# Turning the convolution's features in 32x32 blocks on VectorE, in a fused attention and feed-forward kernel

### Which function is being tuned?

```python
# x (64, 32, 512), cond (64, 128); float32 throughout
x = x + attn(cond_mix(x, cond))               # per-sample 32x32 channel mix, then causal attention, 32 heads
y = conv1d(x, w9, groups=4, padding=4)        # along the 512 features
y = y + (cond @ c_weight.T)[:, :, None] + bias[None, :, None]
# feed-forward on y (64, 32, 512):
base   = einsum('bsi,oi->bso', y, W_org)
q      = einsum('bi,ki->bk', y.mean(axis=1), Wq)
coeffs = softmax(einsum('bk,ek->be', q, lora_keys) / sqrt(128))     # 8 experts
h      = einsum('bsi,eir->bser', y, lora_down)
delta  = einsum('be,bser,ero->bso', coeffs, h, lora_up)
return x + base + delta
```

### Which lines change?

TensorE's transposes of y are gone: VectorE transposes each half of `tmp` in 32x32 blocks straight into the same PSUM bank (`y_transpose`), the first ahead of the softmax sum of block 3, with the low part of y behind it. After that the 128 partitions of y hold the features in another order, so `wd` and `worg` are loaded in four pieces by blocks of 32 partitions, and the four small matmuls of `experts` become sixteen of 32 rows. The context bias of the second half moves from VectorE to ScalarE, behind the first half of the next mix's bias. v's transposition and the mix of a later group move from the start of a period to the end of the one ahead, and in the tail ScalarE takes xph and y ahead of parts of the softmax. Cut to its core:

```diff
@@ -271,6 +272,12 @@
         def _(sp):
             sp.dma_start(start[:, 0:MLP_N], start_d[:, 0:MLP_N]).then_inc(mlp_in, 16)
             sp.dma_start(start[:, MLP_N:START_N], start_d[:, MLP_N:START_N]).then_inc(rest_in, 16)
+
+            def load_by_block(name):
+
+                rows = w_d[name].rearrange("(c l) (r n) -> r l c n", l=SEQ, r=PH)
+                for r in range(PH):
+                    sp.dma_start(raw[name][SEQ * r:SEQ * (r + 1)], rows[r]).then_inc(w_in[name][0], 16)
 
             def load_weight(name):
                 for k in range(2):
@@ -331,7 +338,7 @@
             sp.wait_ge(x_hi, 1)
             sp.wait_ge(x_lo, NQ)
             load_first_x(2)
-            load_weight("worg")
+            load_by_block("worg")
             sp.wait_ge(zeroed, 3)
             sp.wait_ge(kv_hi, 1)
             sp.wait_ge(kv_lo, 1)
@@ -339,7 +346,7 @@
                 src = 32 * (h % 4)
                 sp.dma_start(kdiag[HD * h:HD * (h + 1), :, h, :].bitcast(F32),
                              kv_hl[src:src + HD, :, :].bitcast(F32)).then_inc(k_spread, 16)
-            load_weight("wd")
+            load_by_block("wd")
             for q in range(NQ):
                 load_x1(0, q)
             load_weight("wu")
...
@@ -425,8 +432,10 @@
 
             def experts():
                 for t in range(PH):
-                    mm = pe.matmul(aux[:, 0, t * EXPERTS:(t + 1) * EXPERTS], kp("wq2")[:, t * P:(t + 1) * P],
-                                   kp("keysT"), start=True, stop=True)
+                    for r in range(PH):
+                        at = r * P + t * SEQ
+                        mm = pe.matmul(aux[SEQ * r:SEQ * (r + 1), 0, t * EXPERTS:(t + 1) * EXPERTS],
+                                       kp("wq2")[:, at:at + SEQ], kp("keysT"), start=True, stop=True)
                 mm.then_inc(expert_mm, 1)
 
             def agg():
@@ -534,12 +543,6 @@
                     mm = split_mm(ybank[q], wconv[:, HI, k, :], wconv[:, LO, k, :], xs[HI], xs[LO],
                                   k == 0, k == 2)
                 mm.then_inc(y_mm, 1)
-
-            def transpose_y(b, q):
-                pe.wait_ge(y_t[q], b + 1)
-                for m in range(4):
-                    mm = pe.transpose(ytbank[q][:, m * P:(m + 1) * P], tmp[:, q, m * P:(m + 1) * P], kp("ident"))
-                mm.then_inc(yt_mm, 1)
 
             def coef_scores(b):
...
@@ -639,9 +642,7 @@
                 queries(g + 1, 2)
                 pe.wait_ge(q_lo, 2 * (g + 1) + 1)
                 conv(b, 1)
-                transpose_y(b, 0)
                 queries(g + 1, 3)
-                transpose_y(b, 1)
                 if first:
                     split_ready("worg")
                 base(b, 0)
...
@@ -705,10 +704,7 @@
             lora_up(b, 0)
             conv(g, 0)
             conv(g, 1)
-            lora_up(b, 1, (0,))
-            transpose_y(g, 0)
-            transpose_y(g, 1)
-            lora_up(b, 1, (1,))
+            lora_up(b, 1)
             base(g, 0)
             base(g, 1)
             coef_scores(g)
...
@@ -781,16 +780,18 @@
                 copy(xphase[:, HI, 4 * q:4 * q + 4, 1:P + 1],
                      xin[:, q * DIM:(q + 1) * DIM].rearrange("p (b j) -> p b j", b=4)).then_inc(xph_hi, 1)
 
-            def y_context(b):
-
-                act.wait_ge(y_mm, NQ * b + 1)
+            def y_context(b, q):
+
+                act.wait_ge(y_mm, NQ * b + q + 1)
+                if q == 1 and not is_last(b):
+                    act.wait_ge(v_ready, b + 2)
                 for m in range(4):
-                    last = act.activation(tmp[:, 0, m * P:(m + 1) * P], ybank[0][:, m * P:(m + 1) * P], ACT.Identity,
-                                          bias=ctxb[:, bass.ds(b * GB + m, 1)])
-                last.then_inc(y_t[0], 1)
+                    last = act.activation(tmp[:, q, m * P:(m + 1) * P], ybank[q][:, m * P:(m + 1) * P], ACT.Identity,
+                                          bias=ctxb[:, bass.ds(b * GB + 4 * q + m, 1)])
+                last.then_inc(y_t[q], 1)
 
             def y_split(b, q):
-                act.wait_ge(yt_mm, NQ * b + q + 1)
+                act.wait_ge(y_tr, NQ * b + q + 1)
                 copy(y_part(HI, q), yt_view(q)).then_inc(y_hi, 1)
 
             def coef_exp(b):
@@ -830,15 +831,17 @@
                 xph_split(b, 1)
                 exp(g, 2)
                 exp(g, 3)
-                y_context(b)
+                y_context(b, 0)
                 if more:
                     act.wait_ge(c1_mm, NQ * (g + 3))
                 probs_split(g, 0)
                 y_split(b, 0)
+                if more:
+                    c1_bias(g + 2, 0)
+                y_context(b, 1)
                 probs_split(g, 1)
                 y_split(b, 1)
                 if more:
-                    c1_bias(g + 2, 0)
                     c1_bias(g + 2, 1)
                 q_split(g + 1, 1)
                 if more:
...
@@ -920,13 +923,14 @@
             o_split(b, 0)
             o_split(b, 1)
             exp(g, 0)
+            xph_split(b, 0)
             exp(g, 1)
-            xph_split(b, 0)
+            xph_split(b, 1)
             exp(g, 2)
-            xph_split(b, 1)
-            y_context(b)
+            y_context(b, 0)
+            y_split(b, 0)
+            y_context(b, 1)
             probs_split(g, 0)
-            y_split(b, 0)
             y_split(b, 1)
             exp(g, 3)
             probs_split(g, 1)
@@ -939,7 +943,8 @@
             h_split(b, 1)
             xph_split(g, 0)
             xph_split(g, 1)
-            y_context(g)
+            y_context(g, 0)
+            y_context(g, 1)
             y_split(g, 0)
             y_split(g, 1)
             coef_exp(g)
...
@@ -1048,8 +1053,8 @@
             split_weight("wo", 1)
             mix_diag(2)
 
-            def front_and_back(g, first=False, more=True):
-                if more:
+            def front_and_back(g, first=False, more=True, ahead=True):
+                if first:
                     mix_product(g + 2)
                 if not first:
                     v_spread(g)
@@ -1080,11 +1085,14 @@
                     split_weight("wd", 3)
                     for c in range(PH):
                         split_weight("wu", c)
+                if ahead:
+                    mix_product(g + 3)
 
             front_and_back(1, first=True)
-            with pool.Fori(2, GROUPS - 2) as g:
+            with pool.Fori(2, GROUPS - 3) as g:
                 front_and_back(g)
-            front_and_back(GROUPS - 2, more=False)
+            front_and_back(GROUPS - 3, ahead=False)
+            front_and_back(GROUPS - 2, more=False, ahead=False)
             g = GROUPS - 1
             v_spread(g)
...
@@ -1264,19 +1272,12 @@
                 dve.wait_ge(wo_mm, NQ * b + q + 1)
                 dve.tensor_tensor(x1_of(b)[:, q, :], attn_row(b, q), x1_of(b)[:, q, :], add).then_inc(x1_add, 1)
 
-            def y_context(b):
-
-                q = 1
-                dve.wait_ge(y_mm, NQ * b + q + 1)
-                if not is_last(b):
-                    dve.wait_ge(v_ready, b + 2)
-                dve.tensor_tensor(
-                    tmp[:, q, :].rearrange("p (b j) -> p b j", b=4), ybank[q].rearrange("p (b j) -> p b j", b=4),
-                    ctxb[:, bass.ds(b * GB + 4 * q, 4)].unsqueeze(2).to_broadcast((P, 4, P)), add)\
-                   .then_inc(y_t[q], 1)
+            def y_transpose(b, q):
+                dve.wait_ge(y_t[q], b + 1)
...
@@ -1380,10 +1381,8 @@
             split_weight("wo", 2)
             split_weight("wo", 3)
 
-            def front_and_back(g, first=False, more=True):
+            def front_and_back(g, first=False, more=True, ahead=True):
                 b = g - 1
-                if not first:
-                    v_transpose(g)
                 o_rest(b, 0)
                 o_rest(b, 1)
                 if first:
@@ -1398,8 +1397,6 @@
                     mix_reduce(g + 2, products)
                 else:
                     kv_rest(g + 1)
-                    if more:
-                        mix_reduce(g + 2, products)
                     attn_residual(b, 0)
                     attn_residual(b, 1)
                 s_shifted(g, 0, False)
@@ -1417,10 +1414,11 @@
                 s_total(g, 1)
                 s_transpose(g, 0, False)
                 s_total(g, 2)
+                y_transpose(b, 0)
                 s_transpose(g, 1, False)
-                y_context(b)
                 y_rest(b, 0)
                 s_total(g, 3)
+                y_transpose(b, 1)
                 y_rest(b, 1)
                 y_total(b, 0)
                 y_total(b, 1)
@@ -1444,19 +1442,25 @@
                 h_rest(b, 1)
                 if first:
                     probs_rest(g, 3)
+                dve.wait_ge(h_lo, 2 * (b + 1))
+                v_transpose(g + 1)
+                if ahead:
+                    mix_reduce(g + 3, products)
 
             front_and_back(1, first=True)
```

(42 more changed lines are left out.)

### Where does the old version spend its time?

How to read it: one execution, slowest core, us unless ns; L and a number is a source line. 1 busy time by engine, 2 the same in 40 slices (tenths; PEclk the granted TensorE clock), 3 DMA queues, 4 the chain that set the end, 5 groups by cost and what they waited for, 6 DMA issues and landing times.

```text
span 387.9 us, 6193 instructions
## 1 busy us (share of the span) xinstructions
PE 363.5 (94%) x2200; PEld 321.0 (83%) x2200; DVE 280.8 (72%) x495; ACT 149.6 (39%) x277; POOL 160.5 (41%) x140
## 2 busy tenths in 40 slices
PE   3999789897999999999999999999999996899996
PEld 2689678786898998989898998889898985797795
DVE  2858998876687948985788848994589747785343
ACT  4645754461325422642336321551244413431200
POOL 4486755875346305660447215730246025410000
PEclk9999999998999999999999999999999998999999
DMA  8838104010322112410340022110341003202101
GB/s 277 308 95 294 29 20 144 2 27 3 108 84 82 29 53 82 135 27 0 108 143 28 18 84 92 41 27 0 125 148 21 8 29 108 81 2 81 54 29 54
DMA packets 22642, 29.87 MB, mean 77 GB/s; under 512 B 2400, under 2 KB 12768, under 8 KB 22624
## 3 DMA queue, kind: packets, MB, share of 16 engines
q1 hardware_dynamic: 21872, 28.18, 22.5%
q10 hardware_dynamic: 752, 1.45, 1.1%
HBM read 19.13 MB, written 8.39 MB: 71 GB/s over the span
## 4 chain that ended last, share of the span: by engine, by line
PE 70%; DVE 2%; DMA 2%; ACT 1%; issue 1%; POOL 0%; SPq 0%
PE rows L401 9%; PE feat L401 8%; PE rows L403 8%; PE rows L402 8%; PE feat L402 8%; PE feat L403 8%; PE score L401 4%; PE score L403 4%; PE score L402 4%; PE aux L401 2%; PE aux L402 2%; PE aux L403 2%; PE aux L541 1%; DMA swap<-x 1%; PE score L456 1%
## 5 line engine op out<-in xcount | busy, mean ns | idle before, releaser
L1008 POOL TENSOR_TENSOR soft<-soft,smx 128x512 f32<-128x512 f32 x32 | 33.7, 1052 | 49.7 <-DVE smx L1230 49.5
L995 POOL TENSOR_TENSOR vdiag<-tmp,keep 128x1024 fp32r<-128x1024 f32 x8 | 15.8, 1971 | 88.6 <-PE aux L403 88.5
L767 ACT ACTIVATE soft<-soft 128x512 f32<-128x512 f32 x32 | 20.1, 630 | 66.5 <-POOL soft L1008 66.3
L1019 POOL TENSOR_TENSOR soft<-soft,srec 128x512 f32<-128x512 f32 x32 | 35.7, 1119 | 14.5 <-DVE srec L1237 14.2
L401 PE MATMUL feat<-y,wd 128*128 128x256 f32 x128 | 36.7, 287 | 0.0
L401 PE MATMUL feat<-c,wq 128*128 128x256 f32 x128 | 36.6, 286 | 0.0
L402 PE MATMUL feat<-y,wd 128*128 128x256 f32 x128 | 36.2, 283 | 0.0
L403 PE MATMUL feat<-y,wd 128*128 128x256 f32 x128 | 36.2, 283 | 0.0
L403 PE MATMUL feat<-c,wq 128*128 128x256 f32 x128 | 36.2, 283 | 0.0
L402 PE MATMUL feat<-c,wq 128*128 128x256 f32 x128 | 36.1, 282 | 0.0
L724 ACT ACTIVATE probsT<-soft 128x512 fp32r<-128x512 f32 x32 | 19.9, 631 | 23.7 <-DVE soft L1248 23.6
(11 more groups left out here) (236 smaller groups left out, 1133.2 us busy)
## 6 DMA issues: line engine op xcount, KB each, us to landing
xin<-swap SPq DMA_DIRECT2D x16, 256.0 KB, 2.5
x<-in_x SPq DMA_DIRECT2D x14, 256.0 KB, 2.6
swap<-x SPq DMA_DIRECT2D x14, 256.0 KB, 2.4
out<-x SPq DMA_DIRECT2D x14, 256.0 KB, 2.0
staging<-in_x SPq DMA_DIRECT2D x6, 512.0 KB, 4.4
kdiag<-kv_hl SPq DMA_DIRECT2D x60, 32.0 KB, 2.0
wq_raw<-in_wq SPq DMA_DIRECT2D x2, 512.0 KB, 8.5
wo_raw<-in_wo SPq DMA_DIRECT2D x2, 512.0 KB, 10.7
```

The costliest lines, as they stand in the source:

```text
L767: act.activation(soft[:, p, :], soft[:, p, :], ACT.Exp).then_inc(s_exp, 1)
L995: pool.tensor_tensor(vdiag[:, 0:2 * GB * 4 * HD].rearrange("p (n c d) -> p n c d", c=4, d=HD), vnat.rearrange("p (n e) -> p n e", e=2 * HD ...
L1008: pool.tensor_tensor(s, s, smx[:, p, :].unsqueeze(2).to_broadcast((P, 2 * HC, SEQ)), ALU.subtract).then_inc(s_sub, 1)
L1019: pool.tensor_tensor(s, s, srec[:, p, :].unsqueeze(2).to_broadcast((P, 2 * HC, SEQ)), ALU.mult).then_inc(s_norm, 1)
```

### What were the times without the change?

| what | before |
|---|---|
| time, median of 3 runs | 388.53 us (388.44 to 391.16) |
| the profiled execution's own time / its span | 389.7 us / 387.9 us |
| PE busy | 363.5 us (94% of the span) |
| DVE busy | 280.8 us (72%) |
| POOL busy | 160.5 us (41%) |
| ACT busy | 149.6 us (39%) |
| chain that ended last | PE 70%, DVE 2%, DMA 2%, ACT 1% |
| mean granted TensorE clock | 0.991 |

### Faster or slower?

The edit hardly moved the run time (-0.43%).

The changed kernel takes 388.64 us (median of 20 runs, 385.80 to 390.00) beside 390.24 us for the kernel before (20 runs, 387.53 to 391.50). The ratio is 0.9957, 95% interval 0.9938 to 0.9976: 1.6 us faster, 0.4%. The prediction had 383.8 us.

A forecast was written before the change was run, and what follows sets the result against it. The prediction took TensorE to bound the kernel: 388.5 us, less 7.0 for the transposes, plus 1.5 waiting at base, 0.5 before the last attention and 0.3 at the start, gives 383.8 us, range 381.0 to 387.0.

The forecast's parts named there:

- TensorE bounds the kernel, so what leaves its queue shortens the time, if nothing behind it comes late: Middle periods: TensorE is busy without a gap, so taking y's transposes off it in seven groups saves 7.0 us.
- Eight transposes are worth 1.0 us a group: TensorE's queue: four transposes of y hold it for 0.56 us, four more for about 0.45 us, 1.0 us a group.
- The new way to y costs a wait of 0.25 us at `base`, six times: TensorE reaches base at about 166.85, y's low part is placed at 167.1: 0.25 us in six periods, 1.5 us.
- Nothing gained in the tail: Tail: eight transposes take 1.03 us, but the new VectorE chain ends when base starts, at 367.60: no gain.
- Before the last attention VectorE's chain keeps 0.5 us: Before the last softmax's attention TensorE meets VectorE's unchanged chain, which may keep 0.5 us of the gain.
- The weight loads and small matmuls cost 0.3 us at the start: At the start, blockwise weight loads and twelve extra small matmuls cost perhaps 0.3 us.
- The starting point: Time of the kernel before the change, from which the sum began: 388.5 us.
- The strongest way to the other side: Every period: second half's bias waits behind ScalarE's mix bias, VectorE's queue makes y over 1.2 us late; about 390 us.

### Why was the prediction wrong?

**The main cause.** Taking y's transposes off TensorE saved no time in the six full periods (a period does the softmax of one group beside the convolution and feed-forward of the group before it): one takes 43.0 us beside 42.9 us before. VectorE took the transposes over, and its queue from y to the first hidden block became what ends a period. Before the change it had 0.48 us to spare there, and its low part of y came 0.50 us earlier in the period; after it TensorE waits for the hidden block at `lora_up`, 0.33 to 0.57 us in the second to fifth of these periods. Two runs show it: with the eight transposes put back on TensorE beside VectorE's, the period stayed at 43.0 us; with two low parts of the softmax (0.64 us each) moved on VectorE from ahead of the hidden block into the gaps in which it waits inside that block, and nothing taken away, it fell to 42.35 us and the kernel from 388.64 to 385.67 us. The 1.6 us that were gained come from the tail: in the profiles the changed kernel is 0.7 us ahead at its start, 0.5 us at the end of the full periods and 2.4 us at the last `lora_up`. With ScalarE's new order in the tail undone alone, the kernel took 389.51 us, a ratio of 0.9997 (0.9971 to 1.0023) to the kernel before, beside 0.9957 for the changed kernel.

**TensorE bounds the kernel, so what leaves its queue shortens the time, if nothing behind it comes late.** True before, false after, and this is the step that failed: 7.0 us were forecast from it in seven groups, and the six full periods gave nothing. I looked for a late operand at `base` alone. The freed 0.67 us was larger than the slack of the engine next in line, which stood in the trace before: VectorE idle for 0.48 us ahead of the hidden block, and its low part done at 179.85 us for a `lora_up` at 180.29.

**Eight transposes are worth 1.0 us a group.** Mis-sized: 0.79 us, of which 0.67 us is left behind the 0.12 us of waiting at `base`. I counted from the starts of weight loads (165.42 to 165.98 us, 167.41 to 167.86); those run ahead of their matmuls, by 0.23 us for the first transpose and 0.02 us for the matmul behind them. Matmul starts say 0.35 us for four, and the convolution's end to `base` took 0.67 us less. Over seven groups 0.79 us would have been 5.5 us and not 7.0. Put back on TensorE in the kernel with VectorE's queue shortened, the same eight cost 0.54 us a period. The profile gives each transpose 272 ns. The Trainium skill (TensorE: Matmul & The Clock Gate, Part 4: PE-mode transpose) has about 275 ns in a kernel's context, which the 272 ns agree with. Neither is what a transpose takes from the queue in a row of four, about 0.09 us.

**The new way to y costs a wait of 0.25 us at `base`, six times.** It was 0.12 us in three middle periods and less in the fifth, so that term was too large there; the low part of y's first half came within 0.1 us of where I had placed it. But the wait was 1.92 us in the first period, where VectorE and GpSimd also split weights, and 0.75 us in the sixth, about 3.1 us in all and not 1.5. What the longer way cost was not at `base` but further down the same engine's queue: counted from the start of its period, y's second half is done 0.50 us later than before for a TensorE that is 0.68 us earlier, and 8.8 us of VectorE work without a gap follow.

**Nothing gained in the tail.** Wrong. I followed the last group's y only and passed over ScalarE's reordering in the period ahead of it. The convolution's wait for xph fell from 3.13 to 1.82 us there. The last group itself gained nothing, as forecast: `base` starts 2.50 us earlier, with 2.49 us of it brought along. But the forecast had the bias of y's second half in VectorE's queue there, and the diff gives it to ScalarE.

**Before the last attention VectorE's chain keeps 0.5 us.** About that or more: TensorE was 3.89 us ahead at `base` of the group before the last (331.19 beside 335.08) and 2.84 us at the attention (340.79 beside 343.63), 1.05 us less. Of these, 0.20 us is a wait for y and 0.39 us one for the experts' coefficients, both from VectorE.

**The weight loads and small matmuls cost 0.3 us at the start.** Not seen: at the first convolution the changed kernel's profile is 0.71 us ahead, as it was at the first product with the k and v weights (0.70 us).

**The starting point.** The sum began at 388.5 us, a median of three runs; over 20 runs the kernel before takes 390.24 us. So 4.7 us of gain were forecast and 1.6 us came, and the time itself, 388.64 us beside 383.8 us, is off by another 1.7 us for that.

**The strongest way to the other side.** ScalarE's mix bias ahead of y's second half was named as the danger. With that bias taken ahead of the mix bias and nothing else changed the kernel took 388.55 us, the same: VectorE was busy with a softmax sum until 167.12 us, while the bias was done at 167.06. The rival's price, about 390 us, came near the measured time, but not by that way.

### What carries over to other kernels?

Before taking work off the busiest engine, ask at each later wait of that engine how early its operand is: the smallest of these slacks (here 0.44 us, from 179.85 to 180.29) bounds the gain of a full period, and giving the work to the engine that makes the operand takes from both sides: nothing was left of it. A share of busy time doesn't show it: VectorE is busy for 76% of a period, and is what ends it. The Trainium skill (Perfetto Trace Analysis, Identifying the Most-Contended Engine) says to optimize the engine of the highest occupancy first, and to judge TensorE by the busy share of its weight loads. By that TensorE (88% of a period after the change) stayed ahead of VectorE, yet in the changed kernel the runs decide for VectorE's queue, whose order alone was worth 3.0 us.

Price an instruction of a pipelined engine by the start of the next one of its kind, with it and without it, not by its duration nor by its weight load.

### What did the runs show of the hardware?

Executions of one kernel differ by 2.4 to 5.2 us from lowest to highest, and part of that goes with the granted clock: of the kernel with VectorE's queue shortened, five runs with a mean of 0.995 took 383.80 to 385.24 us, and five with 0.986 to 0.991 took 386.10 to 388.98 us. The profile of that kernel has a mean of 0.995, the others 0.986 to 0.991, by stretches partly at half clock (1.2 of 2.4 GHz) that lie at different places from one profile to the next: 0.56 from 92.5 to 96 us in the kernel before, right behind its 2.4 us wait for the hidden block, and 0.60 from 78 to 81 us in the changed one, behind its 1.92 us wait for y, and 0.57 from 93 to 100 us in the one with the transposes' time put back, behind a wait of 3.3 us for the hidden block. A difference of one or two us between two profiled spans is therefore not yet a difference of the kernels; the length of a period at full clock repeated within 0.1 us.
